# Differential attention and slot experts on eight cores: weight of a head made by GpSimd, loads and projections put elsewhere in the order

**Trace summary.** The page is one execution under the profiler, slowest core; times in us unless marked ns, Lnnn a source line. Parts: engine busy times, 40 slices in busy tenths (PEclk is TensorE's granted clock), DMA queues, the critical chain, the costliest instruction groups (busy, mean ns, idle before and its releaser), DMA issues.

```text
span 257.6 us, 4450 instructions; the slowest of 8 cores (254.8 to 257.6 us)
## 1 busy us (share of the span) xinstructions
PE 224.1 (87%) x1590; PEld 185.3 (72%) x1590; DVE 197.8 (77%) x410; ACT 157.9 (61%) x446; POOL 74.6 (29%) x97
## 2 busy tenths in 40 slices
PE   0498494999879999899999999998997999999990
PEld 0383173777657777677797787777897999899990
DVE  2043637588889999999872379875899999999954
ACT  1010467687889998899784027866566498885100
POOL 5006300111211355741844054000000048193003
PEclk9999778699999999999999999999999999999997
DMA  6959859995781740000079940000089797000002
GB/s 104 371 147 220 179 197 178 269 391 193 183 180 66 166 82 4 0 4 0 4 234 299 291 156 1 0 3 0 3 247 296 215 305 245 0 0 3 0 1 81
DMA packets 10966, 34.27 MB, mean 133 GB/s; under 512 B 1600, under 2 KB 2624, under 8 KB 8640
## 3 DMA queue, kind: packets, MB, share of 16 engines
q1 hardware_dynamic: 10080, 31.17, 43.4%
q10 hardware_dynamic: 864, 2.82, 3.6%
HBM read 29.26 MB, written 4.72 MB: 132 GB/s over the span
## 4 chain that ended last, share of the span: by engine, by line
PE 39%; DVE 37%; DMA 12%; ACT 5%; issue 4%; POOL 2%; POOLq 0%; DVEq 0%; ACTq 0%
DMA qk_scr<-stage 8%; DVE neg_max L980 7%; PE psum L537 6%; DVE w_lo L1106 5%; PE psum L485 4%; DMA w_qk<-in_w_qk 4%; PE psum L512 3%; DVE h_hi L1098 3%; DVE max_run L1110 3%; DVE prob L1001 3%; PE psum L558 3%; DVE h_lo L1099 3%; PE psum L593 2%; DVE logits L1129 2%; DVE attn_t L986 1%
## 5 line engine op out<-in xcount | busy, mean ns | idle before, releaser
L759 ACT ACTIVATE prob<-psum,neg_max 128x512 f32<-128x512 f32 (+3 forms) x128 | 65.8, 536 | 8.8 <-DVE neg_max L980 8.4
L980 DVE TENSOR_REDUCE neg_max<-psum 128x1 f32<-128x384 f32 (+1 forms) x96 | 43.3, 498 | 6.4 <-PE psum L522 5.5
L512 PE MATMUL psum<-k_stack,q_stack 128*128 128x512 f32 (+3 forms) x128 | 41.1, 390 | 7.1 <-ACT prob L759 7.0
L537 PE MATMUL psum<-ident,prob 128*128 128x128 f32 x320 | 42.6, 273 | 0.8 <-POOL prob L859 0.8
L537 PEld LDWEIGHTS psum<-ident,prob 128*128 128x128 f32 x320 | 35.9, 142 | 1.8 <-issue 1.0
L512 PEld LDWEIGHTS psum<-k_stack,q_stack 128*128 128x128 f32 x128 | 22.1, 198 | 18.2 <-ACT prob L759 13.6
L859 POOL TENSOR_TENSOR prob<-prob,weight 128x128 f32<-128x128 f32 (+1 forms) x32 | 15.8, 514 | 66.3 <-DVE weight L995 66.0
L675 PE MATMUL psum<-slots_t,w 128*128 128x128 f32 x256 | 30.0, 275 | 0.9 <-ACT slots_t L803 0.9
L675 PEld LDWEIGHTS psum<-slots_t,w 128*128 128x128 f32 x256 | 29.3, 192 | 1.2 <-issue 1.1
L485 PE MATMUL psum<-x_t,w_qk 128*128 128x256 f32 x64 | 21.4, 465 | 9.8 <-DMA w_qk<-in_w_qk 9.8
L759 ACT ACTIVATION_READ_ACCUMULATOR prob<-psum,neg_max 128x1 f32 x128 | 27.4, 214 | 0.0
(11 more groups left out here) (141 smaller groups left out, 461.1 us busy)
## 6 DMA issues: line engine op xcount, KB each, us to landing
w<-in_w SPq DMA_DIRECT2D x16, 1024.0 KB, 9.0
qk_scr<-stage SPq DMA_DIRECT2D x16, 256.0 KB
q_stack<-qk_scr SPq DMA_DIRECT2D x8, 256.0 KB, 4.5
k_stack<-qk_scr SPq DMA_DIRECT2D x8, 256.0 KB, 5.4
slot_raw<-in_slot ACTq DMA_DIRECT2D x1, 1024.0 KB, 12.2
q_stack<-qk_scr SPq DMA_DIRECT2D x8, 128.0 KB, 4.9
k_stack<-qk_scr SPq DMA_DIRECT2D x8, 128.0 KB, 6.2
b_sb<-in_b SPq DMA_DIRECT2D x1, 1024.0 KB, 11.5
```

Source lines behind the costliest of these rows:

```text
L512: mm(s_bank(n)[:, col:col + KEYS[qt]], q_stack[hg % 2][:, branch, a % GH, P * qt:P * qt + P], k_stack[hg % 2][:, a % GH, 0:KEYS[qt]], star ...
L537: last = mm(t_bank(n)[:, col + P * (qt - j):col + P * (qt - j) + P], prob[a % P_SLOTS][:, branch, P_COL[qt] + P * j:P_COL[qt] + P * j + P] ...
L759: last = ac(prob[a % P_SLOTS][:, branch, P_COL[qt]:P_COL[qt] + KEYS[qt]], s_bank(n)[:, col:col + KEYS[qt]], ACT.Exp, scale=-1.0, bias=neg_ ...
L980: last = v.tensor_reduce(neg_max[:, a, branch, qt:qt + 1], s_bank(n)[:, col:col + KEYS[qt]], AX.X, ALU.min)
```

**Old kernel.**

- time, median of 3 runs: 259.85 us (259.51 to 260.2)
- profiled execution, its own time: 259.53 us
- span of its slowest core: 257.6 us
- attention with scores, about: 36 to 134 us of the span
- busy over the span: PE 87%, DVE 77%, ACT 61%, POOL 29%
- CR, DVE L990, 128x4: 0.16 us, 16 times
- CW, DVE L995, 128x4: 0.21 us, 16 times
- half of CD on GpSimd, POOL L859: two operations, 0.97 us together
- chain that ended last: PE 39%, DVE 37%, DMA 12%, ACT 5%, issue 4%, POOL 2%

**Computes.**

```python
A1 = where(causal, einsum(Q1, K1) * scaling, -inf)       # for each of 16 heads
A2 = where(causal, einsum(Q2, K2) * scaling, -inf)
attn = softmax(A1) - lam * softmax(A2)                   # lam: one number per head
O = attn @ V
O = O / sqrt(mean(O * O) + EPS) * rms_scale * (1 - LAMBDA_INIT)
x = layernorm(x + Oc @ Wo.T)                             # then the experts, and a second layer norm
```

**Patch.** The weight of a head was made by VectorE: a reciprocal of sum2 (CR), then sum1 x (-lambda) x reciprocal (CW). Now GpSimd makes it at its own CD step: a product, a power with exponent -1, another product, and then its half of the scaling. VectorE at CD waits for that weight and scales its half. CR and CW are still in ORDER, but no engine does anything there. CD stands at 8.5 units of the head (9.1 before), MR of a group at 52.8 (52.2 before). In MR of group 1, behind the group's own power, GpSimd scales w_o, which it did in MR of group 0 ahead of the power. The loads of w_o, x, b1, b2 and of the first expert's weights, which were issued behind the stacks of group 1, are issued behind those of group 3; three small constants stay where the loads were. The projections of groups 2 and 3 start at units 3, 5, 13 and 19 (6, 11, 16 and 21 before), with their steps spread over 7.1 units (5.3 before).

```diff
--- before.py
+++ after.py
@@ -77,15 +77,15 @@
 
 
 
-HEAD_STEPS = (("CR", 0, 6.0), ("CW", 0, 8.5), ("CD", 0, 9.1), ("T", 0, 10.7), ("TE", 0, 11.2), ("T", 1, 11.4),
-              ("T", 2, 13.1), ("TE", 1, 14.3), ("TE", 2, 14.8))
-GROUP_STEPS = (("PW", 0, 29.8), ("PV", 0, 33.2), ("PV", 1, 37.5), ("PV", 3, 42.1), ("PV", 2, 44.5), ("OC", 0, 47.4),
-               ("OS", 0, 49.3), ("MS", 0, 50.1), ("MR", 0, 52.2), ("RW", 0, 55.9), ("RT", 0, 56.9), ("RX", 0, 59.4))
-QK_STEPS = (("Q0", 0.3), ("Q1", 1.3), ("Q2", 2.3), ("QK", 3.3), ("QH", 4.3), ("QL", 5.3))
-QK_FROM = {(2, 0): 6, (2, 1): 11, (3, 0): 16, (3, 1): 21}
+HEAD_STEPS = (("CR", 0, 6.2), ("CW", 0, 7.1), ("CD", 0, 8.5), ("T", 0, 10.4), ("T", 1, 11.4), ("TE", 0, 12.4),
+              ("T", 2, 13.8), ("TE", 1, 14.4), ("TE", 2, 14.6))
+GROUP_STEPS = (("PW", 0, 28.9), ("PV", 0, 34.9), ("PV", 1, 39.0), ("PV", 3, 39.9), ("PV", 2, 44.5), ("OC", 0, 48.1),
+               ("OS", 0, 49.2), ("MS", 0, 50.3), ("MR", 0, 52.8), ("RW", 0, 56.0), ("RT", 0, 56.8), ("RX", 0, 59.7))
+QK_STEPS = (("Q0", 0.0), ("Q1", 0.4), ("Q2", 1.7), ("QK", 3.6), ("QH", 5.1), ("QL", 7.1))
+QK_FROM = {(2, 0): 3, (2, 1): 5, (3, 0): 13, (3, 1): 19}
 OTHER_STEPS = (("LD", 0, 0, 2.5), ("LA", 0, 0, 4.5))
 
-LATE_PV = (("PW", 0, 67.1), ("PV", 0, 69.5), ("PV", 1, 72.7), ("PV", 3, 73.4), ("PV", 2, 73.5))
+LATE_PV = (("PW", 0, 69.3), ("PV", 0, 73.0), ("PV", 1, 73.5), ("PV", 3, 76.4), ("PV", 2, 76.7))
 
 
 
@@ -174,7 +174,7 @@
         neg_lam = keep("neg_lam", [P, H])
         neg_max = keep("neg_max", [P, H, 2, NT])
         row_sum = keep("row_sum", [P, H, 2, NT])
-        powers = keep("powers", [P, 2, 16])
+        powers = keep("powers", [P, 3, 16])
         inv_sum2 = keep("inv_sum2", [P, H, NT])
         weight2 = keep("weight2", [P, H, NT])
         eps_sum = keep("eps_sum", [P, HG, NT, GH])
@@ -315,15 +315,15 @@
         def s_seq(h, u):
             return NU * h + u
 
-        (first_in, qk_in, v_in, mask_in, slot_in, lam_in_s, ident_in, late_in, b_in) = (sem(x) for x in (
-            "first_in qk_in v_in mask_in slot_in lam_in_s ident_in late_in b_in").split())
+        (first_in, qk_in, v_in, mask_in, slot_in, lam_in_s, ident_in, const_in, wo_in, x_in, b_in) = (sem(x) for x in (
+            "first_in qk_in v_in mask_in slot_in lam_in_s ident_in const_in wo_in x_in b_in").split())
         w_in = [sem(f"w_in{e}") for e in range(E)]
         (misc_ready, qk_hi, staged, scores_ready, masked, exp_done, trans_ready, o_ready, o_copied,
          o_squared, ms_ready, inv_ready, wide_ready, dve_chain, pool_chain, slot_squares, slot_norms,
-         slots_normed, inverted, weighed, scaled, scaled_p, mask_ready, lam_dots, lam_exps, lam_ready, wo_scaled, consts_ready, eps_ready) = (sem(x) for x in (
+         slots_normed, inverted, lam_rows, weighed, scaled, scaled_p, mask_ready, lam_dots, lam_exps, lam_ready, wo_scaled, consts_ready, eps_ready) = (sem(x) for x in (
              "misc_ready qk_hi staged scores_ready masked exp_done trans_ready o_ready o_copied "
              "o_squared ms_ready inv_ready wide_ready dve_chain pool_chain slot_squares slot_norms "
-             "slots_normed inverted weighed scaled scaled_p mask_ready lam_dots lam_exps lam_ready wo_scaled consts_ready eps_ready").split())
+             "slots_normed inverted lam_rows weighed scaled scaled_p mask_ready lam_dots lam_exps lam_ready wo_scaled consts_ready eps_ready").split())
         misc_free = {k: sem(f"misc_free{k}") for k in BANKS}
         trans_free = [sem(f"trans_free{k}") for k in range(2)]
         stage_out = [sem(f"stage_out{k}") for k in range(2)]
@@ -342,7 +342,7 @@
 
             return trans_free[n % 2], n // 2 + 1
 
-        minus_half, half = (powers[:, k] for k in range(2))
+        minus_half, half, minus_one = (powers[:, k] for k in range(3))
 
 
         (wo_ready, x1_ready, bn_ready, stats_ready, bounded, rstd_ready, z_ready, xt_ready, xt_hi, xt_read, xn_split, sn_split,
@@ -440,14 +440,14 @@
                         for k in range(2):
                             load_stack(a, k)
                     if (a, b) == (1, 1):
-
-                        for dst, name, s in ((w_o, "w_o", late_in), (rms_col, "rms_col", late_in),
-                                             (head_mean, "head_mean", late_in), (x_res, "x", late_in),
-                                             (gamma, "gamma", late_in), (b1_sb, "b1", b_in), (b2_sb, "b2", b_in)):
-                            sp.dma_start(dst[:], t[name]).then_inc(s, 16)
-                        for e in range(W_EARLY):
-                            sp.dma_start(w1_sb[e][:], t["w1"][e]).then_inc(w_in[e], 16)
-                            sp.dma_start(w2_sb[e][:], t["w2"][e]).then_inc(w_in[e], 16)
+                        for dst, name in ((rms_col, "rms_col"), (head_mean, "head_mean"), (gamma, "gamma")):
+                            sp.dma_start(dst[:], t[name]).then_inc(const_in, 16)
+
+                for dst, name, s in ((w_o, "w_o", wo_in), (x_res, "x", x_in), (b1_sb, "b1", b_in), (b2_sb, "b2", b_in)):
+                    sp.dma_start(dst[:], t[name]).then_inc(s, 16)
+                for e in range(W_EARLY):
+                    sp.dma_start(w1_sb[e][:], t["w1"][e]).then_inc(w_in[e], 16)
+                    sp.dma_start(w2_sb[e][:], t["w2"][e]).then_inc(w_in[e], 16)
 
 
                 sp.wait_ge(scores_ready, NU * H)
@@ -565,7 +565,7 @@
 
                         pe.wait_ge(o_squared, a + 1)
                         if a == 0:
-                            pe.wait_ge(late_in, 16 * 5)
+                            pe.wait_ge(const_in, 16 * 3)
                         for qt in range(NT):
                             last = mm(misc_bank(n)[:, GH * qt:GH * qt + GH],
                                       o_sq[a % 2][:, P * qt:P * qt + P], head_mean[:], start=True, stop=True)
@@ -581,7 +581,7 @@
                     elif kind == "WR":
 
                         pe.wait_ge(exp_done, NU * H - S_BANKS + a + 1)
-                        pe.wait_ge(late_in, 16 * 5)
+                        pe.wait_ge(x_in, 16)
                         mm(psum[:, a, 0:D], ident[:], x_res[:, a, :], start=True, stop=False)
                     elif kind == "WO":
 
@@ -842,7 +842,7 @@
                     pool.wait_ge(pool_chain, chained[0])
 
                 g.memset(q_stack[0][:].bitcast(F32), 0.0).then_inc(stacks_zero[0], 1)
-                for k, value in enumerate((-0.5, 0.5)):
+                for k, value in enumerate((-0.5, 0.5, -1.0)):
                     last = g.memset(powers[:, k], value)
                 g.memset(eps_col[:], EPS).then_inc(consts_ready, 1)
                 chain(last)
@@ -853,6 +853,15 @@
                 for kind, a, b in ORDER:
                     if kind == "CD":
 
+                        pool.wait_ge(exp_done, NU * (a + 1))
+                        if a == 0:
+                            pool.wait_ge(lam_ready, 1)
+                        g.tensor_scalar(weight2[:, a], row_sum[:, a, 0], neg_lam[:, a:a + 1], None, ALU.mult)\
+                            .then_inc(lam_rows, 1)
+                        g.tensor_tensor(inv_sum2[:, a], row_sum[:, a, 1], minus_one[:, 0:NT], ALU.pow).then_inc(inverted, 1)
+                        pool.wait_ge(lam_rows, a + 1)
+                        pool.wait_ge(inverted, a + 1)
+                        g.tensor_tensor(weight2[:, a], weight2[:, a], inv_sum2[:, a], ALU.mult).then_inc(weighed, 1)
                         pool.wait_ge(weighed, a + 1)
                         for qt in POOL_TILES:
                             p2 = prob[a % P_SLOTS][:, 1, P_COL[qt]:P_COL[qt] + KEYS[qt]]
@@ -879,14 +888,15 @@
                         else:
                             g.tensor_tensor(lo, whole, hi.bitcast(F32), ALU.subtract).then_inc(sn_split, 1)
                     elif kind == "MR":
-                        if a == 0:
-
-                            pool.wait_ge(late_in, 16 * 5)
-                            g.tensor_scalar(w_o[:], w_o[:], rms_col[:, 0:1], 1.0 - LAMBDA_INIT, ALU.mult, ALU.mult)\
-                                .then_inc(wo_scaled, 1)
                         if a < HG - 1:
                             pool.wait_ge(ms_ready, a + 1)
                             g.tensor_tensor(inv_rms[:, a], mean_sq[:, a], minus_half, ALU.pow).then_inc(inv_ready, 1)
+                        if a == 1:
+
+                            pool.wait_ge(const_in, 16 * 3)
+                            pool.wait_ge(wo_in, 16)
+                            g.tensor_scalar(w_o[:], w_o[:], rms_col[:, 0:1], 1.0 - LAMBDA_INIT, ALU.mult, ALU.mult)\
+                                .then_inc(wo_scaled, 1)
 
 
                 for qt in range(NT):
@@ -985,15 +995,6 @@
                         dve.wait_ge(trans_ready, n + 1)
                         v.tensor_copy(attn_t[a % AT_SLOTS][:, T_AT[b]:T_AT[b] + T_SIZE[b]],
                                       t_bank(n)[:, 0:T_SIZE[b]]).then_inc(trans_free[n % 2], 1)
-                    elif kind == "CR":
```

(8 more changed lines are left out.)

**Estimate beforehand.** The prediction took VectorE to bound attention up to about 100 us, then TensorE and VectorE nearly level to 134 us. Its terms, -7 + 8.5, made it about 1.5 us slower, 261.3 us, in a range of 257 to 265 us.

**Outcome.** The edit cost 1.8% of the run time.

The changed kernel took 265.08 us (median; 263.69 the lowest). Beside the kernel before in the same runs the ratio is 1.018, 95% interval 1.0155 to 1.0205: 4.7 us slower. The prediction was slower, by 1.5 us, in a range of 257 to 265 us; the measured time lies at its upper end. In some launches some of the cores run longer, at a lower clock than the others: the medians hold these launches, the ratios leave them out on both sides.

What follows compares the result with a forecast made beforehand.

Steps and rivals of the forecast that it cites:

- The stalls: Behind MR of groups 0 and 1, VectorE waits for GpSimd's weight: 4.7 us, and in group 1 some 5.9 us.
- What of the stalls reaches the end: Of 10.6 us of waits, scores in PSUM and VectorE's idle time absorb perhaps 2; about 8.5 us reach the end.
- The lead of loads and projections: In 48 to 80 us, spread projections started earlier give back some 4 us of VectorE's 5.7 us idle.
- up to about 100 us VectorE bounds the kernel: Attention up to about 100 us: VectorE is busy through its score units, waiting only where projection steps come too close.
- The loads: Moved from a full DMA stretch into an idle one, they give little by themselves; no size given.
- CR and CW: Without them VectorE saves at most 0.37 us a head, really nearer 0.2: 3 us over 16 heads.
- its gain of 7 us: Early projections, moved loads and VectorE's two dropped small operations together: about 7 us faster.

**Why the prediction had the side right and the size wrong.**

The main cause: the changed kernel is 4.7 us slower because GpSimd, walking the list in order, makes the power of a group (2.90 us) before the weight of the head that follows it, and VectorE waits for that weight, 4.49 us in group 0 and 5.70 us in group 1; TensorE runs dry behind each wait and comes back at half its clock. This costs more than loads and projections put elsewhere give. With GpSimd's order alone turned round at these two heads the kernel took 255.35 us instead of 265.08; with the weight made by VectorE, and all else of the change kept, 253.94.

- **The stalls.** The prediction saw that VectorE would wait for the weight at these two places, for 4.7 and 5.9 us. It measured 4.49 and 5.70. This step was right.
- **What of the stalls reaches the end.** The prediction let 8.5 of 10.6 us reach the end; the rest was to vanish in idle time that VectorE had left and behind scores already in PSUM. This was the term that was mis-sized. The kernel with the weight on VectorE runs at 0.9757 of the time before, the changed one at 1.018; the difference, 0.0423 of 260 us, is 11.0 us, more than both waits together (10.2 us). What the prediction left out is TensorE's clock. TensorE ran dry for 4.51 and 4.93 us, and came back at half speed: the granted clock was 0.50 in 98 to 104 us, and 0.58 on average in 128 to 136 us. With matmuls of no use in just these gaps, and the stalls as they were (4.50 and 5.71 us), the clock was 1.00 and the kernel ran at 1.0037 of the time before, 3.7 us less. So the 11.0 us are 7.3 us of waiting and 3.7 us of clock, each to about 1 us by the intervals of the ratios. Without the clock, the prediction's 8.5 us would have been somewhat too high.
- **The lead of loads and projections.** The prediction took 4 us for them. This step, too, was mis-sized: with the weight on VectorE and the rest of the change kept, the kernel is 6.3 us faster than before (0.9757), and VectorE's mean-square step of the first group (MR of group 0) comes 7.8 us sooner (92.1 against 99.9 us). The other steps that the change moved in the order are in these 6.3 us; no run separates them. The prediction held that up to about 100 us VectorE bounds the kernel and waits only where projections stand too close. In 44 to 50 us it was TensorE: before the change it was busy for 5.89 of these 6 us at a granted clock of 0.53, VectorE for 4.39 us. In the changed kernel the clock is 1.00 there. How much of the lead that is, no run shows.
- **The loads.** The prediction gave them little by themselves. Alone they do give something, about 4 us of lead at that step with the projections at their old places, and they are needed: with the loads back at their old place and the projections early, ScalarE waited 7.2 us for one store behind them and the kernel took 273.08 us; with the loads late and the projections back at their old places it took 269.25 us. What the prediction missed is that projections can only come early if the queue is free.
- **CR and CW.** The prediction counted 3 us for VectorE's two small operations, the reciprocal and the product. No run shows that: with the weight on VectorE the kernel was not slower than with it on GpSimd in the better order (0.9757 against 0.980, intervals that overlap; the latter still has waits of 2.19 and 1.05 us), and the first MR, ten heads in, came about 1 us later (1.1 us on the slowest cores, 1.0 by the means of eight). So they are worth about 1 us up to there.

Put together by the runs: -6.3 us for loads, projections and the other moved steps, +7.3 us for two stalls (with what VectorE saves already in it) and +3.7 us for the clock make +4.7 us, as they must, each being the difference of two measured kernels. The prediction had -7 and +8.5; its missing 3.2 us are about the clock's. That its gain of 7 us came near 6.3 was luck: the 4 us for projections were too little, and the 3 us for the two small operations stand for something that no run shows.

On the clock, the Trainium skill, "TensorE: Matmul & The Clock Gate", section "What's actually happening", says: "the default state is throttled, and activity releases the throttle." The rows agree: 0.50 behind an idle gap, 1.00 with the gap filled. The Trainium skill, "TensorE: Matmul & The Clock Gate", section "Terms", puts the penalty at about the throttled time x (1 - K/N), where K of N clock pulses are let through. By the clock of 0.58 in 96 to 104 us and 0.76 in 122 to 136 us, that is 6.7 + 6.7 us at half speed, so 6.7 us as an estimate by that page of the Trainium skill; the run with the gaps filled shows 3.7 us, and the measurement decides. In part of the throttled time, as in 98 to 99.7 us, TensorE had nothing to do.

**What to carry to other kernels.**

Work moved to an idle engine joins that engine's queue: look at which instruction stands ahead of it at each of its places, and at what that one waits for, not at the engine's busy share (29% here before, and still two waits of some 5 us). When an in-order engine is given something that others wait for, put it ahead of long work with a later reader. And price a stall that empties TensorE by its length and, where the trace shows one, by the half-speed stretch behind it.

**What the runs showed of the hardware.**

GpSimd's power has a price by columns: 0.55 us for 128x1, 1.05 us for 128x4, 2.90 us for 128x16. A reciprocal of 128x4 on VectorE shows as 0.16 us, so the move replaced 0.4 us of VectorE (0.16 + 0.21) by 1.5 us of GpSimd (0.30 + 1.04 + 0.20).

In the two gaps of TensorE, 4.51 and 4.93 us long, its granted clock fell to 0.50, and with work back at 99.72 and 128.71 us it stood there until about 104 and 135 us. With 18 and 20 small float32 matmuls in these gaps, 4.29 and 4.63 us of them, it was 1.00 throughout.
